# ScalarE's order in the last attention, and two spectral passes in halves of 2048 columns

### Which function is being tuned?

```
h = relu(layernorm(x));  h3 = h @ W.T            # third layer
s = leaky_relu(a_dst[:, None] + a_src[None, :]) * (adj > 0)
e = exp(s - max(s, 1)) * (adj > 0)
x = x + elu((e / (sum(e, 1) + 1e-08)) @ h3)

h = relu(layernorm(x))                           # fourth layer
x_spec = einsum('nk,nc->kc', adj, h)             # pass SPEC: contracts over the rows n of adj
x = x + einsum('nk,kc->nc', adj, exp(-evals * t)[:, None] * x_spec)   # pass BACK
```

### Which lines change?

In the last attention, ScalarE's exponential of step n stands ahead of `slopes(n+2)`, where it stood behind it. The five operations and the four buffers are the same.

Both spectral passes go over 2048 columns at a time. A load is one tile of 128 rows by 2048 columns (rows of 8 KB, 1 MB as before); each tile is multiplied into four banks with one stationary tile, banks 0 to 3 in the first half and 4 to 7 in the second. ScalarE copies four banks out after each half (`copy_result`), and TensorE transposes them one at a time after tiles 3 to 6 of the next half (`turn_result`), those of the very last half at the end. Loops on ScalarE, VectorE, TensorE and SyncE there are written out.

```diff
--- before.py
+++ after.py
@@ -312,14 +312,19 @@
+                elif p in (PASS_SPEC, PASS_BACK):
+                    for n in range(STEPS):
+                        half, t, slot = n // T, n % T, n % G
+                        if p == PASS_SPEC and n < G:
+                            sp.wait_ge(S["gat_w_ready"], STEPS - G + n + 1)
+                        else:
+                            sp.wait_ge(freed[slot], used[p] + n // G + 1)
+                        sp.dma_start(ring[slot], streams[p][t * P:(t + 1) * P, half * HALF:(half + 1) * HALF])\
+                            .then_inc(loaded[slot], 16)
                 else:
                     v = streams[p].rearrange("(t p) i -> p t i", p=P)
-                    if p == PASS_SPEC:
-                        for g in range(G):
-                            sp.wait_ge(S["gat_w_ready"], STEPS - G + g + 1)
-                            sp.dma_start(groups[g], v[:, B * g:B * g + B, 0:CH]).then_inc(loaded[g], 16)
-                    with sp.Fori(1 if p == PASS_SPEC else 0, Q) as q:
+                    with sp.Fori(0, Q) as q:
...
@@ -733,9 +720,46 @@
-            product(PASS_SPEC, 2, H, (S["h_ready"], 3 * G))
-            pe.wait_ge(S["chunk_stored"], 3 * Q)
-            product(PASS_BACK, 3, M1)
+            def turn_result(u, half, b):
+                q, bank = B * half + b, banks[B * half + b % 2]
+                pe.wait_ge(S["chunk_evacuated"], 8 * u + q + 1)
+                if b >= 2 and u == 2:
+                    pe.wait_ge(S["chunk_stored"], u * Q + q - 1)
+                elif b >= 2:
+                    pe.wait_ge(S["ready_to_store"], q - 1)
+                for k in range(B):
+                    last = pe.transpose(bank[:, k * P:(k + 1) * P], out_c[:, b * CH + k * P:b * CH + (k + 1) * P], ident[:])
+                last.then_inc(S["chunk_turned"], 1)
+
+            def stream(p, u, stationary):
+                for n in range(STEPS):
+                    half, t, slot = n // T, n % T, n % G
+                    if u == 2 and half == 0 and t % B == 0:
+                        pe.wait_ge(S["h_ready"], 3 * G + t // B + 1)
+                    if u == 3 and half == 0 and t % B == 0:
+                        pe.wait_ge(S["chunk_stored"], 2 * Q + t // B + 1)
...
+                    pe.wait_ge(loaded[slot], 16 * (used[p] + n // G + 1))
+                    for b in range(B):
+                        last = pe.matmul(banks[B * half + b][:], stationary[:, t, :], ring[slot][:, b * CH:(b + 1) * CH],
+                                         start=(t == 0), stop=(t == T - 1))
+                    last.then_inc(freed[slot], 1)
+                    if 3 <= t < 3 + B:
+                        if half:
+                            turn_result(u, 0, t - 3)
+                        elif u == 3:
+                            turn_result(2, 1, t - 3)
+
+            stream(PASS_SPEC, 2, H)
+            stream(PASS_BACK, 3, M1)
+            for b in range(B):
+                turn_result(3, 1, b)
@@ -1043,10 +1067,10 @@
             for n in range(STEPS):
+                act.wait_ge(S["gat_logit_ready"], n + 1)
+                act.activation(gat_p[n % 4], gat_p[n % 4], ACT.Exp).then_inc(S["gat_exp_ready"], 1)
                 if n + 2 < STEPS:
                     slopes(n + 2)
-                act.wait_ge(S["gat_logit_ready"], n + 1)
-                act.activation(gat_p[n % 4], gat_p[n % 4], ACT.Exp).then_inc(S["gat_exp_ready"], 1)
@@ -1081,19 +1105,29 @@
-            with act.Fori(0, Q) as q:
-                evacuate(q, PASS_SPEC, 2)
-                for b in range(B):
-                    last = act.activation(M1[:, bass.ds(q * B + b, 1), :].rearrange("p b c -> p (b c)"),
-                                          banks[1][:, b * C:(b + 1) * C], ACT.Copy,
-                                          scale=s[:, 7, :][:, bass.ds(q * B + b, 1)])
-                last.then_inc(S["chunk_stored"], 1)
-            with act.Fori(0, Q) as q:
-                evacuate(q, PASS_BACK, 3)
...
+            def copy_result(p, u, half):
+                act.wait_ge(freed[G - 1], used[p] + B * (half + 1) + 1)
+                act.wait_ge(S["chunk_turned"], 8 * u + B * half)
+                for b in range(B):
+                    act.activation(out_c[:, b * CH:(b + 1) * CH], banks[B * half + b][:], ACT.Copy)\
+                        .then_inc(S["chunk_evacuated"], 1)
+
+            def scale_result(half):
+                for q in range(B * half, B * half + B):
+                    act.wait_ge(S["chunk_turned"], 8 * 2 + q + 1)
+                    for k in range(B):
+                        last = act.activation(M1[:, B * q + k, :], banks[B * half + q % 2][:, k * C:(k + 1) * C], ACT.Copy,
+                                              scale=s[:, 7, B * q + k:B * q + k + 1])
+                    last.then_inc(S["chunk_stored"], 1)
+
+            for half in range(2):
+                copy_result(PASS_SPEC, 2, half)
+                scale_result(half)
+            for half in range(2):
+                copy_result(PASS_BACK, 3, half)
@@ -1633,11 +1667,11 @@
-            with dve.Fori(0, Q) as q:
+            for q in range(Q):
                 dve.wait_ge(S["chunk_turned"], q + (3 * Q + 1))
-                settle(dve, "dve_settled")
-                x4 = X[:, bass.ds(q * B, B), :]
-                v.tensor_tensor(x4, x4, banks[1][:].rearrange("p (b c) -> p b c", b=B), ALU.add).then_inc(S["ready_to_store"], 1)
+                x4 = X[:, q * B:q * B + B, :]
+                v.tensor_tensor(x4, x4, banks[B * (q // B) + q % 2][:].rearrange("p (b c) -> p b c", b=B), ALU.add)\
+                    .then_inc(S["ready_to_store"], 1)
```

More of the change, by code:

```diff
@@ L733, in _ @@
             turn_denominators(1)
-            product(PASS_SPEC, 2, H, (S["h_ready"], 3 * G))
-            pe.wait_ge(S["chunk_stored"], 3 * Q)
-            product(PASS_BACK, 3, M1)
+            def turn_result(u, half, b):
[15 more added lines that the diff above has]
+                        pe.wait_ge(S["chunk_stored"], 2 * Q + t // B + 1)
+                    if t == 0 and (u, half) == (3, 0):
+                        pe.wait_ge(S["chunk_stored"], 2 * Q + B)
+                    if t == 0 and (u, half) == (3, 1):
+                        pe.wait_ge(S["chunk_stored"], 3 * Q)
+                    pe.wait_ge(loaded[slot], 16 * (used[p] + n // G + 1))
[12 more added lines that the diff above has]
+                turn_result(3, 1, b)
         @block.scalar
@@ L1083, in _ @@
             act.wait_ge(S["exp_out"], Q + 1)
-            with act.Fori(0, Q) as q:
-                evacuate(q, PASS_SPEC, 2)
+            def copy_result(p, u, half):
+                act.wait_ge(freed[G - 1], used[p] + B * (half + 1) + 1)
+                act.wait_ge(S["chunk_turned"], 8 * u + B * half)
                 for b in range(B):
-                    last = act.activation(M1[:, bass.ds(q * B + b, 1), :].rearrange("p b c -> p (b c)"),
-                                          banks[1][:, b * C:(b + 1) * C], ACT.Copy,
-                                          scale=s[:, 7, :][:, bass.ds(q * B + b, 1)])
-                last.then_inc(S["chunk_stored"], 1)
-            with act.Fori(0, Q) as q:
-                evacuate(q, PASS_BACK, 3)
-                act.wait_ge(S["ready_to_store"], q + 1)
-                settle(act, "act_settled")
+                    act.activation(out_c[:, b * CH:(b + 1) * CH], banks[B * half + b][:], ACT.Copy)\
[12 more added lines that the diff above has]
+                copy_result(PASS_BACK, 3, half)
         @block.vector
```

### Where does the old version spend its time?

How to read it: one execution, slowest core, us unless ns; L and a number is a source line. 1 busy time by engine, 2 the same in 40 slices (tenths; PEclk the granted TensorE clock), 3 DMA queues, 4 the chain that set the end, 5 groups by cost and what they waited for, 6 DMA issues and landing times.

```text
span 3049.5 us, 21288 instructions
## 1 busy us (share of the span) xinstructions
PE 2209.0 (72%) x5969; PEld 941.5 (31%) x5969; DVE 2045.3 (67%) x2432; ACT 1637.3 (54%) x1518; POOL 63.1 (2%) x88
## 2 busy tenths in 40 slices
PE   4665453345689999999985799400388885999998
PEld 3112121112334444444333344200122322444443
DVE  7977999999589888888676555588688885000000
ACT  1004888988677777777557243377567774100000
POOL 1000000000000000000000000000000000000000
PEclk9657677777899999999997899755699997999999
DMA  7995677766623233333300688599655553898995
GB/s 254 387 390 199 232 278 266 261 237 235 242 87 109 97 105 129 98 109 97 130 22 1 198 273 283 183 377 384 230 193 183 190 192 100 277 296 280 301 299 167
DMA packets 216696, 638.19 MB, mean 209 GB/s; under 512 B 10778, under 2 KB 15178, under 8 KB 181418
## 3 DMA queue, kind: packets, MB, share of 16 engines
q1 hardware_dynamic: 210560, 606.41, 58.2%
q0 software_dynamic: 6064, 30.92, 2.6%
HBM read 630.80 MB, written 6.49 MB: 209 GB/s over the span
## 4 chain that ended last, share of the span: by engine, by line
PE 54%; DVE 17%; issue 13%; ACT 8%; SPq 3%; DMA 3%; DVEq 1%; ACTq 0%; POOL 0%; POOLq 0%
PE bank L598 22%; PE bank L479 14%; PE bank L671 7%; DVE arena L1327 7%; PE bank L723 4%; SPq L265 3%; DVE arena L1607 2%; ACT arena L1012 2%; ACT arena L1049 2%; DMA arena<-in_adj 1%; PE bank L563 1%; PE bank L728 1%; PE bank L586 1%; DVE arena L1188 1%; DVE arena L1113 1%
## 5 line engine op out<-in xcount | busy, mean ns | idle before, releaser
L598 PE MATMUL bank<-arena 128*128 128x512 f32 x1536 | 661.0, 593 | 13.4 <-DVE arena L1412 13.4
L479 PE MATMUL bank<-arena 128*128 128x512 f32 x1024 | 447.0, 596 | 34.1 <-ACT arena L1075 32.4
L563 PE MATMUL bank<-arena 128*128 128x512 f32 x512 | 251.0, 652 | 284.6 <-ACT arena L832 246.6
L1327 DVE CUSTOM_DVE_ANT_0 arena<-arena 128x2048 f32<-128x2048 bf16 x192 | 432.8, 2304 | 25.1 <-ACT arena L825 19.1
L1412 DVE TENSOR_TENSOR arena<-arena 128x2048 f32<-128x2048 f32 x192 | 433.5, 2285 | 4.0 <-ACT arena L867 2.1
L825 ACT ACTIVATE arena<-arena,nmx 128x2048 f32<-128x2048 f32 x192 | 384.3, 2002 | 62.6 <-DVE nmx L1327 48.8
L598 PEld LDWEIGHTS bank<-arena 128*128 128x128 f32 x1536 | 292.4, 190 | 381.8 <-issue 381.4
L867 ACT ACTIVATE arena<-arena 128x2048 f32<-128x2048 f32 x128 | 244.5, 1911 | 142.6 <-DVE arena L1401 142.6
L1640 DVE TENSOR_TENSOR arena<-arena,bank 128x512 f32 x8 | 5.5, 688 | 436.9 <-PE bank L493 436.9
L723 PE MATMUL bank<-arena 128*128 128x512 f32 x512 | 240.2, 612 | 72.0 <-DVE arena L1607 72.0
L479 PEld LDWEIGHTS bank<-arena 128*128 128x128 f32 x1024 | 193.8, 191 | 275.8 <-issue 275.2
(11 more groups left out here) (234 smaller groups left out, 2182.3 us busy)
## 6 DMA issues: line engine op xcount, KB each, us to landing
arena<-in_adjT SPq DMA_DIRECT2D x384, 1024.0 KB, 5.5
arena<-in_adj SPq DMA_DIRECT2D x192, 1024.0 KB, 5.4
arena<-e_d POOLq DMA_DIRECT2D x6, 1024.0 KB, 10.1
arena<-nm_d POOLq DMA_DIRECT2D x6, 1024.0 KB, 7.1
arena<-gat_d POOLq DMA_DIRECT2D x6, 1024.0 KB, 8.7
arena<-in_x SPq DMA_DIRECT2D x4, 512.0 KB, 6.6
hT_d<-arena POOLq DMA_DIRECT2D x1, 2048.0 KB, 6.6
sup_d<-arena POOLq DMA_DIRECT2D x8, 256.0 KB, 4.3
```

What stands on the lines that cost most here:

```text
L479: last = pe.matmul(banks[0][:], stationary[:, B * g + b, :], groups[g][:, b, :], start=(g == 0 and b == 0), stop=(g == G - 1 and b == B - 1))
L563: last = pe.matmul(banks[2][:], H[:, t, :], groups[4 + g % 4][:, b, :], start=(t == 0), stop=(t == T - 1))
L598: last = pe.matmul(banks[B * half + b][:], hW[:, t, h * C:(h + 1) * C], probs[k % 4][:, b * CH:(b + 1) * CH], start=(t == 0 and h == 0), s ...
L1327: v.tensor_tensor_reduce(logits[k % 3], mask, e_row, FAR_UNIT, FAR, ALU.add, ALU.min, nmx[:, k:k + 1]).then_inc(S["logits_ready"], 1)
```

### How fast was the old version?

| | |
|---|---|
| runs shown | 3054.08 us median of 3 (3053.84 to 3056.0) |
| the profiled execution | 3051.14 us, its span from first to last instruction 3049.5 us |
| busy, share of the span | TensorE 72%, VectorE 67%, ScalarE 54%, GpSimd 2% |
| mean granted TensorE clock | 0.870 of full speed |

### Did it help?

The kernel now needs 2.4% less time.

The changed kernel takes 2980.08 us, median of four runs (2975.06 to 2982.22), against 3054.27 of the kernel before: 0.9755 of its time, with an interval of 0.974 to 0.9769. Predicted were 2986 us, with a range of 2974 to 3014. The profiled execution took 2981.2 us (span 2979.5); the sum of the prediction, made against the profiled execution before, gave 2982.6.

What follows compares the result with a forecast made beforehand. The attention was taken as bound by a ScalarE-order loop, 5.5 us a step, the spectral passes as losing time between chunks; 51.9 + 20.6 - 4 = 68.5 off 3051.14 gave 2982.6, plus 2.94 about 2986 us, range 2974 to 3014.

Steps and rivals of the forecast that it cites:

- The loop: Last attention: slope n+2, exponential n, mask n, matmul n take 11.0 us per two steps, 5.5 a step, setting the pace.
- The rival in which ScalarE's order has no effect: Last attention: another loop of 11.0 us for two steps remains, so reordering gains nothing there; 3038 us, chance 0.03.
- TensorE as the next bound: Last attention: with the loop cut, TensorE paces at 4.60 us a step, VectorE 0.13 behind; 51.9 us saved.
- The rival of VectorE as the pace: Last attention: VectorE or ScalarE paces instead of TensorE; 2996 us, or 3012 with half the gain lost; chance 0.15.
- Half-time: Middle of the attention: ScalarE's copies of banks, then denominators, stall TensorE 1.8 and 1.6 us; slow matmuls add 1.7.
- The groups of transposes: TensorE: five groups in the attention at 0.5 us, 2.5 together; twelve in the spectral passes at 0.49, 5.9 together.
- The spectral passes: Removing waits between chunks and passes and for the first rows shortens them from 469.6 to 449.0 us, 20.6 saved.
- The cover of 10.3 us: Spectral half boundaries: the other half's four banks hide ScalarE's copies, which take 2.1 us.
- The loads: Spectral passes: wider-row loads cost nothing; rival of loads not overlapping, 5.4 us each, gives 3228 us, slower-by-loads chance 0.03.
- The point from which the loads would have decided: Spectral passes: at 4.04 us a load, 260 GB/s, loads would use up the whole gain of 68 us.
- The end: After the last matmul: four quarters of copies, transposes, adds and stores remain; 4 us lost, bounds 2 to 8.
- The rule on bank cycling: Spectral halves: cycling PSUM banks could lower TensorE's clock; rival up to 3426 us, chance 0.02; the heads pass spoke against it.

Runs made afterwards that it cites:

- e1: Kernel before with only the attention's exponential n moved ahead of slopes(n + 2); 2996.75 us, ratio 0.9824.
- e3: Kernel before with the slope still ahead of the exponential, but of step n+1 in place of n+2; 3003.25 us, ratio 0.9843.
- e5: Changed kernel without the attention's column sums for 30 of the 32 tiles of each half; 2960.13 us, ratio 0.97 to the kernel before.
- e2: Changed kernel with the attention's exponential put back behind slopes(n + 2), so only the spectral halves are new; 3029.27 us, ratio 0.9927 to the kernel before.
- e4: Kernel before with 512-column spectral chunks kept, but two banks in turn and each chunk's transposes inside the next chunk; 3036.25 us, ratio 0.9951.
- e6: Changed kernel with only one load at a time under way in the spectral passes; 3151.26 us, one run.
- e7: Changed kernel with at most two loads under way in the spectral passes; 2973.14 us, one run.
- e8: Changed kernel with BACK in 512-column chunks on two banks and ScalarE's half-time copies spread over more steps; 2976.40 us, ratio 0.975 to the kernel before.
- r2: Rerun, beside the changed kernel on one chip, of its variant with BACK in two-bank chunks and half-time copies spread out; 2973.87 us, ratio 0.9747.
- r1: Changed kernel, nothing altered, run again on one chip beside its mixed variant; 2977.75 us, ratio 0.9758 to the kernel before.

### Why was the prediction right, point by point?

- **The loop.** Shown: e1 cuts it at the exponential and e3 at the lookahead, and both come to 4.60 us a step. The rival in which ScalarE's order has no effect fell.
- **TensorE as the next bound, at 4.60.** Shown by the changed kernel's chain and by e5, which moved the pace to 4.47 and no lower; that is also the value that the prediction took for VectorE from its starts, and not 4.76 from its durations. The rival of VectorE as the pace fell by these 0.13 us: in the changed kernel TensorE waits for VectorE three times in the attention, at the start and at half-time.
- **Half-time.** The two stalls were sized right (1.8 and 1.6, measured 1.78 and 1.40). Two terms were not: the slow matmuls after the stall (1.7 predicted, none here), and the slow first step (1.9 predicted, 6.74 - 3.70 = 3.0). Together 0.6 too much. Both are matters of the granted clock. The first step ran at 0.52 (2177.6 to 2184.0), the matmuls after the stalls at 1.00 (2340 to 2350). Slow matmuls did follow e3's stall of 4.06 us (clock 0.67 from 2330.8 to 2336.0), and in the kernel before they followed a stall of 1.89 that had others of 1.71 ahead of it (clock 0.64 from 2361.3 to 2366.0). What decides it was not tried. In all nine profiles with the shorter way to the first product that step takes 6.3 to 6.7 us, in the three with the old order (before, e2, e4) 5.4 to 5.6; why is open.
- **The groups of transposes** in the attention cost 0.4 a step and not 0.5 (2359.51 - 2354.52 = 4.99 a step by the changed kernel's timeline, against 4.60), 0.5 us in all; in the spectral passes 0.43 and not 0.49, 0.7 in all.
- **The spectral passes.** 447.0 for 449.0: the transposes, five slow records at the start for six (0.5), and a record's pace, 3.434 us for eight, that was rounded up to 0.43 (0.8). e4 gets 16.5 of the 22.6 by the second bank, and what is left has its place in the start and in three groups of transposes; nothing is left over for the loads' new shape. The cover of 10.3 us in the prediction is three tiles; the transposes come after four, 13.7 us.
- **The loads** at nothing: shown by e6 and e7. The point from which the loads would have decided, 4.04 us a load, lies between one load at a time (some 5 us) and two (no wait at 3.44).
- **The end.** +3.2 for +4. The prediction took a value near the adds, and the adds do end earlier than it had them (4.2 us after the last product for 4.7). What the chain of waits ends in is the four stores, issued 1.11 us apart, the last 6.26 us after the last product.
- **The rule on bank cycling.** Four banks in turn ran for 445 us at clock 1.00 without idle time in the changed kernel, as in the heads pass. In the attention before TensorE also took four banks in turn, with 1.71 us of idle time ahead of every second step, and the clock was 0.99 all the same. So these passes do not show what the Trainium skill, page "TensorE: Matmul & The Clock Gate", section "A second HAM failure mode: psum-queue depth-cycling", reports of its kernel. Where TensorE works in short bursts with waits between them and its clock does swing is the recurrent cells (the last section).
- **The median** is 6 us below the prediction, and the profiled execution 1.4. The 1.4 are in part luck: the changed stretches saved 4.1 us more than predicted (attention and its start 1.2, normalising 0.1, passes 2.0, end 0.8), and 2.6 of that were lost in the recurrent cells, which the change does not touch. The rest of the difference of the median is the spread of the runs, which the last section takes up.

### What carries over to other kernels?

When no engine is full and the chain of waits repeats the same round trip, count how many steps the round trip spans and divide: it is cut by letting it span more steps (another place in the order, less lookahead), without one operation being faster, and what follows is read from the starts of unhindered steps. Price the engine that is second in the same way before working on the first: here 0.97 us a step taken from TensorE is worth 0.13 in the steps. Work that sits between two groups of matmuls is hidden by a second PSUM bank; wide halves add a longer end, which belongs in the sum.

### What did the runs show that was not expected?

The runs of the changed kernel differ by 7 us, those of the kernel before by 12 (3044.14 to 3056.59, beside e5 to e8), and the profiles show where a good part of it lies: in the recurrent cells of the first layer (1514 to 1633), which no experiment touches. The same instructions take 113 to 119 us there, the longer the lower the granted clock of TensorE. These are the busy times of that stretch in the changed kernel:

```profile
1514.30:1633.00 118.70, 99.36 (x211) 42.23 (x212) 76.27 (x173) 63.77 (x144) 7.59 (x6) 0.87 0.12 47
```

and in e7, the fastest of the profiles there:

```profile
1512.50:1625.40 112.90, 92.36 (x211) 38.92 (x212) 75.68 (x173) 63.91 (x145) 7.60 (x6) 0.95 0.14 51
```

Clock 0.87 against 0.95 is 5.8 us, of the 8.0 by which the two spans differ. All twelve profiles stand in this order: 118.8 us at 0.87 (the changed kernel, e4, e8), 117.6 at 0.90 (r2), 115.7 to 116.0 at 0.91 (before, e1, e2, e5, e6, r1), 114.8 at 0.94 (e3), 113.0 at 0.95 (e7). TensorE's work there comes in bursts with waits between them, and some bursts run at the lower of its two levels: the same pair of matmuls (L605) takes 1.96 us at clock 0.51 (from 1555.6) and 1.02 at 0.99 (from 1564.2). Why a burst is granted one level in one run and the other in the next is not shown. The attention of the changed kernel repeats within 302.35 to 302.78 us over four profiles (its own, e6, e7, r1) and the passes in halves within 446.71 to 447.60 over five, so a few microseconds are better read from them than from medians.

DMA's busy share says little about how near the loads are to a bound. It is 0.85 in the changed kernel and 0.86 with two loads in flight, and in both TensorE never waits for a load. In e6 it is only 0.63, and there TensorE waits for loads 105 times. The waits say it, the share does not.
